# Turned rows and convolution moved behind the projections, and rows normalised one iteration ahead

### What does this kernel compute?

```
x = x + delta(layernorm(x))       # the stage of the change
x = x + moe(layernorm(x));  x = x + linear_recurrence(layernorm(x));  x = x + moe(layernorm(x))

def delta(y):                     # per sequence
    h = silu(sum(conv_w[:, i] * pad(y, 3)[i:i+L] for i in range(4)))
    q, k, v = h @ Wq, h @ Wk, h @ Wv          # q and k scaled to norm 1 per head
    beta, g = sigmoid(h @ Wb), h @ Wg
    # per head and chunk of rows, state S carried from chunk to chunk:
    #   A = tril((k*beta) @ k.T, -1);  U = solve(I + A, v*beta - (k*beta) @ S)
    #   o = q @ S + tril(q @ k.T) @ U;  S = S + k.T @ U
    return (rms(o) * norm_w * silu(g)) @ Wo
```

### What was edited?

Turning the rows moves from slots 19 and 20 to slots 9 and 11, the two halves of the convolution from slots 30 and 34 (21 and 40 in the ramp) to 13 and 16, their SiLU to 14 and 17. So they stand behind the eight projections (slots 0 to 7) and ahead of the turned keys (22 and 26). Variances, the power and the normalisation move from slots 7, 8 and 9 of iteration i, for group i + 3, to slots 18, 20 and 29, for group i + 4; group 0 keeps its early slots in iteration -3, which also does group 1. The waits follow from the order. The cut diff:

```diff
-        L_VAR = 7
-        L_RSTD = 8
-        L_Y = 9
-        L_T = 19
-        L_CONV = ((30, 34), (21, 40))
-        L_H = ((33, 34), (21, 40))
+        L_VAR = (7, 18)
+        L_RSTD = (8, 20)
+        L_Y = (9, 29)
+        L_TAPS = 10
+        L_SETUP = 18
+        L_T = (9, 11)
+        L_CONV = (13, 16)
+        L_H = (14, 17)
...
-        def ramp(g):
-            return int(1 <= g <= 2)
+        def ahead(i, t, at):
+            return 0 if i == -3 and t == at[0] else i + 4 if 1 <= i + 4 < B and t == at[1] else None
...
# VectorE; GpSimd (L_RSTD) and ScalarE (L_Y) likewise
-            def stage_l(g, t):
-                if t == L_VAR:
+            def stage_v(i, t):
+                g = ahead(i, t, L_VAR)
+                if g is not None:
...
# TensorE
-                    if t == L_CONV[ramp(g)][r]:
+                    if t == L_CONV[r]:
                         pe.wait_ge(s("taps"), 1)
                         pe.wait_ge(s("d_yT"), g * GPB + GPB)
-                        pe.wait_ge(s("d_kqTs"), 2 * (g - 1) if ramp(g) and r == 0 else 2 * g)
+                        if g >= 2:
+                            pe.wait_ge(s("d_kqTs"), 2 * (g - 1))
...
-                        pe.wait_ge(s("d_yT"), min(g + 2, B) * GPB)
+                        pe.wait_ge(s("d_h"), min(g + 2, B) * GPB)
                         pe.wait_ge(s("d_kqTs"), 2 * g + z)
-                        if ramp(g + 1):
-                            pe.wait_ge(s("d_h"), (g + 1) * GPB + 1)
```

More of the change, by code:

```diff
@@ L626, in power @@
                 return pool.tensor_tensor(shift[:, :], shift[:, :], rstd[:, :], ALU.mult)
-            def stage_l(g, t):
-                if t == L_RSTD:
+            def stage_v(i, t):
+                g = ahead(i, t, L_RSTD)
+                if g is not None:
                     pool.wait_ge(s("d_var"), g + 1)
@@ L690, in _ @@
                         stage_a(i + 2, t)
-                    if 0 <= i + 3 < B:
-                        stage_l(i + 3, t)
-                    if i == -3 and t == L_RSTD + 1:
+                    stage_v(i, t)
+                    if i == -3 and t == L_RSTD[0] + 1:
                         decays()
@@ L760, in _, with stage_v @@
             marks = {}
-            def stage_l(g, t):
-                if t == L_VAR:
+            def stage_v(i, t):
+                g = ahead(i, t, L_VAR)
+                if g is not None:
                     ve.wait_ge(s(f"x_in{[k for k, (g0, g1) in enumerate(LOADS) if g0 <= g < g1][0]}"), 16 * B)
                     variances(g * BPB, BPB, "d_var", "d_y", g * BPB)
-                if g == 0 and t == L_T:
+                if i == -3 and t == L_TAPS:
                     ve.wait_ge(s("w_in"), 16 * N_W)
@@ L1402, in normalise, with stage_v, stage_l @@
                         .then_inc(s(y_sem), 1)
-            def stage_l(g, t):
-                if t == L_Y:
+            def stage_v(i, t):
+                g = ahead(i, t, L_Y)
+                if g is not None:
                     act.wait_ge(s("d_rstd"), g + 1)
                     normalise(g * BPB, lambda j: y[:, j, :], rstd, shift, "d_y")
+            def stage_l(g, t):
                 for r in range(2):
-                    if t == L_T + r:
+                    if t == L_T[r]:
                         act.wait_ge(s("d_T"), g * GPB + r + 1)
@@ L1419, in stage_l @@
                             .then_inc(s("d_yT"), 1)
-                    if t == L_H[ramp(g)][r]:
+                    if t == L_H[r]:
                         act.wait_ge(s("d_conv"), g * GPB + r + 1)
@@ L1560, in _ @@
                         stage_a(i + 2, t)
+                    stage_v(i, t)
                     if 0 <= i + 3 < B:
                         stage_l(i + 3, t)
-                    if i == -3 and t == L_T + GPB:
+                    if i == -3 and t == L_SETUP:
                         act.wait_ge(s("setup_T"), 1)
@@ L1722, in stage_l @@
             def stage_l(g, t):
-                r = t - L_T
-                if 0 <= r < 2:
+                if t in L_T:
+                    r = L_T.index(t)
                     for c in range(CG):
```

### Where does the old version spend its time?

One profiled execution on the slowest core, in us unless ns is written; L12 is line 12 of the kernel. 1 busy time (PEld: TensorE's weight loads), 2 busy tenths in 40 slices (PEclk: granted clock), 3 DMA queues, 4 the chain that ended last, 5 costly groups with the idle time before them and its releaser, 6 DMA issues.

```text
span 1370.0 us, 33072 instructions
## 1 busy us (share of the span) xinstructions
PE 1007.4 (74%) x11963; PEld 737.2 (54%) x11963; DVE 1070.2 (78%) x3207; ACT 719.3 (53%) x1541; POOL 793.7 (58%) x670
## 2 busy tenths in 40 slices
PE   4657768677786565799999964676664599999950
PEld 2224455555555454588888852343333388788840
DVE  2386798989989884689888845998888589788845
ACT  3344353553534221567777744656665477777730
POOL 3332257566655516457777651268888757777650
PEclk9677778696876656699999985766676699999985
DMA  5100101111110102369788833122111669788839
GB/s 133 53 23 26 49 25 61 36 50 45 64 60 30 59 3 98 131 220 307 253 278 289 274 103 114 34 81 70 39 39 46 221 217 297 251 271 289 285 109 348
DMA packets 78625, 184.33 MB, mean 135 GB/s; under 512 B 16735, under 2 KB 44826, under 8 KB 68224
## 3 DMA queue, kind: packets, MB, share of 16 engines
q1 hardware_dynamic: 51280, 142.04, 31.0%
q0 software_dynamic: 17280, 35.70, 7.4%
q10 hardware_dynamic: 9904, 4.49, 1.2%
HBM read 131.20 MB, written 52.79 MB: 134 GB/s over the span
## 4 chain that ended last, share of the span: by engine, by line
PE 30%; DVE 23%; POOL 21%; issue 14%; ACT 6%; DMA 4%; SPq 1%; POOLq 0%; DVEq 0%; ACTq 0%
POOL xs L653 11%; POOL res L703 6%; PE ps L1739 6%; PE ps L1959 2%; PE ps L1961 2%; PE ps L1960 2%; DMA res<-orow,idt 2%; PE ps L1971 2%; PE ps L1973 2%; PE ps L1972 2%; DVE prod L829 2%; PE ps L1777 2%; DVE t_p L833 1%; PE ps L1797 1%; ACT y L1401 1%
## 5 line engine op out<-in xcount | busy, mean ns | idle before, releaser
L703 POOL DMA_INDIRECT res<-orow,idt x284 | 295.3, 1040 | 124.2 <-issue 81.8
L653 POOL DMA_INDIRECT xs<-ysc,slot_u x256 | 281.4, 1099 | 114.4 <-issue 73.9
L1149 DVE TENSOR_TENSOR hidl<-hidf,hidh 128x512 fp32r<-128x512 f32 (+1 forms) x320 | 198.6, 636 | 19.7 <-ACT hidh L1593 14.0
L1591 ACT ACTIVATE hidf<-ps,wb 128x512 f32<-128x512 f32 (+1 forms) x320 | 198.5, 655 | 5.7 <-PE ps L1961 4.9
L1959 PE MATMUL ps<-yTh,wb 128*128 128x512 f32 (+1 forms) x320 | 126.5, 395 | 0.0
L1971 PE MATMUL ps<-hidh,wb 128*128 128x512 f32 (+1 forms) x320 | 124.6, 389 | 0.0
L1961 PE MATMUL ps<-yTh,wb 128*128 128x512 f32 (+1 forms) x320 | 119.2, 373 | 0.0
L1960 PE MATMUL ps<-yTl,wb 128*128 128x512 f32 (+1 forms) x320 | 119.1, 372 | 0.0
L1973 PE MATMUL ps<-hidh,wb 128*128 128x512 f32 (+1 forms) x320 | 117.8, 368 | 0.0
L1972 PE MATMUL ps<-hidl,wb 128*128 128x512 f32 (+1 forms) x320 | 117.4, 367 | 0.0
L1601 ACT ACTIVATE out_t<-ps,wb 128x512 f32<-128x512 f32 (+1 forms) x80 | 51.4, 642 | 113.9 <-PE ps L1973 113.9
(11 more groups left out here) (293 smaller groups left out, 2567.4 us busy)
## 6 DMA issues: line engine op xcount, KB each, us to landing
wb<-wblob SPq DMA_DIRECT2D x80, 1032.0 KB
xt<-xs SPq DMA_DIRECT2D x62, 288.0 KB
wblob<-hl SPq DMA_DIRECT2D x16, 512.0 KB
fin<-res SPq DMA_DIRECT2D x14, 512.0 KB, 10.6
hidf<-res SPq DMA_DIRECT2D x10, 512.0 KB, 4.2
res<-orow,idt POOLq DMA_INDIRECT x284
xs<-ysc,slot_u POOLq DMA_INDIRECT x256
rs<-res SPq DMA_DIRECT2D x8, 512.0 KB, 4.4
```

The lines of the kernel that those rows point to most:

```text
L653: pool.indirect_dma_start(xs[:, :], bass.IndirectOffsetOnAxis(slot_u[:, g % 2, k, n:n + 1], 0), ysc[:, g % 2, n, :], None).then_inc(s(f"mo ...
L703: pool.indirect_dma_start(res[m][:, :], bass.IndirectOffsetOnAxis(idt[:, t % IR, j:j + 1], 0), orow[:, t % OR, j, :], None, bounds_check=2 ...
L1149: ve.tensor_tensor(hidl[:, t % 2, c, 0:n], hidf[:, t % 2, c, 0:n], hidh[:, t % 2, c, 0:n].bitcast(F32), ALU.subtract)\
L1591: ins = act.activation(hidf[:, t % 2, c, 0:n], ps[:, c, 0:n], ACT.Gelu_apprx_tanh, bias=b_col)
```

### How fast was the old version?

| | before |
|---|---|
| median of 3 runs | 1366.52 us (1366.06 to 1366.82) |
| profiled execution | 1372.05 us |
| its span | 1370.0 us |
| delta stage, read from the chain and the windows | about the first 520 us |
| one steady iteration | about 59 us |
| DVE, PE, ACT, POOL busy in 271.5 to 330.5 us | 54.34, 45.25, 27.32, 36.91 us |
| PE's granted clock there | 0.76 |
| ACT, rows y normalised, 128 blocks, busy over the span | 51.0 us |

### What happened to the run time?

New time over old: 1.0153, so slower.

| | before | after |
|---|---|---|
| median | 1366.49 us (1366.06 to 1366.82, 4 runs) | 1387.68 us (1385.93 to 1390.18, 4 runs) |
| ratio, 95% interval | | 1.0153 (1.0137 to 1.017) |
| span of the profiled execution | 1370.0 us | 1383.9 us |
| VectorE starts the inverse of group 0, 1, ... 7 | 63.54, 111.45, 170.34, 229.92, 288.71, 347.27, 407.30, 464.37 | 65.11, 109.35, 165.31, 231.05, 297.88, 363.74, 425.06, 482.02 |
| first block turned in the stage behind (the moe stage) | 563.8 us | 579.2 us |

The kernel became slower by 1.5%. The stream transpose that opens each inverse (n_p) marks the iterations: the distance between two marks is one iteration. It went from 47.91 to 44.24 and from 58.89 to 55.96 us while the pipeline fills, from 58.98 to 66.14 us in the mean of the three steady iterations, from 60.03 to 61.32 in the next, and stayed at 57 in the last.

The account below looks back on a forecast made before the run. VectorE's waits in program order were taken to bound the steady iterations: +30 us there, less 12 in the filling ones, net +18, cut to +16 for overlap, giving 1382 us, range 1363 to 1397.

Parts of the forecast that it names:

- VectorE's waits count, as no work is removed: Steady iterations: VectorE, busy 54.3 of 59 us in program order, sets the pace, so each place where it must wait counts.
- The normalisation ahead of the square costs 3 us: Steady iterations: ScalarE normalises, 3.2 us a set, directly ahead of the square that VectorE took up at once: 3 us more.
- The logits come 6 us late, and the variances add 2.5 us: Steady iterations: convolutions ahead in TensorE's queue delay the router's logits 6 us; variances, 2.5 us, then follow that wait.
- The empty end of the iteration gives back 2.4 us: Iteration end: without the convolutions, VectorE's 1.32 us wait for TensorE and about as much for grams go, 2.4 us back.
- Three steady iterations lose 9 us each and the fourth 3: Delta stage: 6 + 2.5 + 3 - 2.4 = 9 us in three iterations, 3 in the fourth, which normalises nothing: +30.
- The filling iterations gain 12 us: Three filling iterations: second convolution leaves the gram-to-projection chain in two, variances leave the reciprocal norms' chain in the third: 4 + 5 + 3.
- The way to the other side: Strongest opposing case: convolutions slip into TensorE's idle gaps, logits only 2 us late; with filling gains, 1358 us; faster 0.17.
- took off 2 for overlap: Whole kernel: the net loss of +18 us was cut to +16 for what overlaps.

### Why was the prediction right in direction and near in size?

The kernel went from 1366.49 to 1387.68 us (ratio 1.0153, 1.0137 to 1.017); forecast were 1382 us and a slower kernel. The main cause is that VectorE, which sets the pace of the delta stage, waits 10.4 us in a steady iteration where it waited 2.8: for ScalarE's square, which now stands behind 3.2 us of normalisation, and for TensorE, whose convolutions now stand ahead of the router's logits and no longer keep its clock up at the end of the iteration (a granted 0.57 there, where it was 0.98). With the normalisation moved two slots back, behind the square, the kernel took 1376.7 us; with the convolutions put back into their old slots as well, 1369.4 us, the same as the kernel before beside it (1370.05 us).

- *VectorE's waits count, as no work is removed.* Right. The listed waits plus 56.0 to 56.5 us give the iteration in the kernel before, the kernel after and the variants.
- *The normalisation ahead of the square costs 3 us.* Right: a wait of 2.85 us, and 0.6 us for GpSimd's power that follows from the square. Moving it alone took 3.1 us off an iteration.
- *The logits come 6 us late, and the variances add 2.5 us because they no longer fill the time ahead.* Right in kind, but mis-sized: 2.44 us of waiting for the logits and 1.09 us for weights prepared behind the convolution's SiLU, 3.5 in place of 8.5 us. The logits ended 29.6 us after the start of the iteration, 2.5 us later than before (27.1). The estimate took the convolutions, the turning of the router's rows and the logits near the times of before. But with the convolutions in that stretch the granted clock there was 0.93, near TensorE's upper level, against 0.54 before (columns of the rows below, of before and then of after: time, busy time of PE, PEld, DVE, ACT and POOL, granted clock, DMA share, GB/s), and the logits took 1.95 us instead of 3.59, a turn 0.60 instead of 1.11.

```profile
246.00:260.00 14.00, 9.81 (x188) 8.39 (x188) 13.66 (x50) 5.64 (x16) 12.05 (x3) 0.54 0.19 59
```

```profile
248.00:264.00 16.00, 11.60 (x120) 6.66 (x108) 12.12 (x47) 5.68 (x16) 10.77 (x1) 0.93 0.17 51
```

- *The empty end of the iteration gives back 2.4 us.* Wrong; this step failed. The wait of 1.32 us for the state did go, but the waits for grams and outputs rose from 1.5 to 3.5 us. The convolutions had kept the clock up there: 0.98 over the last 15 us before, with TensorE busy for 14.1 of them, and 0.57 after, busy for 9.5. The Trainium skill, "TensorE: Matmul & The Clock Gate", section "What's actually happening", says that the array is throttled by default and that activity releases it; the trace agrees, by those two windows. With filler matmuls in that stretch the clock came back, and the outputs took 1.16 us again instead of 2.08. With the convolutions in their old place it was 0.94, and the wait for outputs was gone. The give-back was a loss of 0.7 us.
- *Three steady iterations lose 9 us each and the fourth 3.* They lost 7.2 us in the mean and 1.3: 22.8 us in place of 30.
- *The filling iterations gain 12 us: 4 and 5 from two convolutions that leave the chain, 3 from the variances.* They gained 5.0. Between the first and the second inverse, where the first of those convolutions left the chain, 3.7 us were gained. Between the second and the third, the other convolution left it, and so did the wait for the reciprocal norms behind the variances (1.0 us); VectorE's waits for the chunk and the state there fell from 9.0 to 2.5 us. But only 2.9 of the 7 to 8 us forecast for these two remained, as new waits stand in this stretch: 2.8 us for the square, 1.4 for prepared weights and 0.9 more for outputs. The square is not the whole of it: with the normalisation behind it that wait was gone, but the one for grams grew from 1.9 to 3.9 us, and the stretch took 0.9 us less. Ahead of the first inverse 1.6 us were lost: ScalarE now normalises group 1 directly ahead of the first copies of the projections, which start at 32.67 in place of 30.14 us. The forecast had overlooked that the normalisation moved ahead sits there on the path.
- *The way to the other side: the logits only 2 us late, and 1358 us.* The logits came 2.5 us late, and the kernel still lost. The 1358 us do not follow from the forecast's own terms: 2 + 2.5 + 3 - 2.4 is 5.1 us in each of three iterations, 15 us against a gain of 12, so about 1370 us.

So the loss and the gain were both forecast too large, and their errors cancel: the trace has 22.8 - 5.0 = 17.8 us (17.65 at the start of the last inverse), the forecast had 18 and took off 2 for overlap. That the sum is so near is luck. Of the 21.2 us between the medians, the two profiled executions show 13.9, so the size is settled only to some microseconds. How VectorE's waits split is read from one profiled execution of each kernel. What was not run is the convolution ahead of the router with the clock at the end held up by useful work; how much of the rest each of the two effects has there stays open.

### What carries over to other kernels?

Where one engine sets the pace in program order, cost a move by what the other in-order engines will have queued ahead of the next piece that it waits for: two slots on ScalarE, an engine busy for less than half of the iteration, were worth some 10 us of the time. Work taken off TensorE's path can slow what stays there, since the work that filled the stretch also kept the clock up; read the granted clock of the stretch that is emptied and of the one that is filled, and take durations at the level that each will have. A sum that comes out right can still hold two terms that are both too large: check each against the trace.

### What was not expected of the hardware?

TensorE's clock went with the work: without its convolutions the last 15 us of the iteration fell from a granted 0.98 to 0.57, and the stretch that received them rose from 0.54 to 0.93. The same 16 logit matmuls, in that stretch in both kernels, took 1.95 us after and 3.59 before. Filler put into a stretch at the low level first pays at that level: 3.78 us for 4 matmuls at 0.50 and 6.00 for 8 at 0.67, where 8 of them took 3.67 at 1.00.
